# Self attention: the value matmuls of a group one head later

**Profiler page.** The page is one execution under the profiler, slowest core; times in us unless marked ns, Lnnn a source line. Parts: engine busy times, 40 slices in busy tenths (PEclk is TensorE's granted clock), DMA queues, the critical chain, the costliest instruction groups (busy, mean ns, idle before and its releaser), DMA issues. The chain is left out here.

```text
span 1295.1 us, 26530 instructions
## 1 busy us (share of the span) xinstructions
PE 1078.3 (83%) x8602; PEld 746.6 (58%) x8602; DVE 697.0 (54%) x3341; ACT 604.6 (47%) x1521; POOL 480.5 (37%) x728
## 2 busy tenths in 40 slices
PE   6999787899949999989996868885769999962883
PEld 4777565677615666664444746884543444541773
DVE  7667384233368677645464650114748888755012
ACT  3554466333358676534222423332653666631553
POOL 4767426143317445531005464442020000067343
PEclk8999799899979999999996966997775999975887
DMA  9789701231179970010830033662050222005533
GB/s 250 223 231 175 199 18 50 83 99 42 39 112 125 164 110 2 2 56 27 165 72 2 2 109 113 169 175 96 16 157 21 59 67 69 22 21 166 144 96 103
DMA packets 141862, 124.60 MB, mean 96 GB/s; under 512 B 14014, under 2 KB 116832, under 8 KB 141736
## 3 DMA queue, kind: packets, MB, share of 16 engines
q1 hardware_dynamic: 130584, 106.77, 35.9%
q0 software_dynamic: 7168, 12.83, 3.0%
q10 hardware_dynamic: 3984, 3.42, 0.8%
HBM read 88.12 MB, written 37.70 MB: 97 GB/s over the span
## 5 line engine op out<-in xcount | busy, mean ns | idle before, releaser
L955 ACT ACTIVATE L_Z<-L_Z,L_nmx 128x154 f32<-128x154 f32 x256 | 105.1, 413 | 43.2 <-DVE L_nmx L1002 43.1
L3483 DVE CUSTOM_DVE_ANT_0 L3s_masked<-L3s_psS,L3s_trilw 128x512 f32<-128x512 f32 (+3 forms) x256 | 109.7, 486 | 24.0 <-PE L3s_psS L3310 23.5
L325 POOL TENSOR_TENSOR L_Z<-L_Z,L_mx 128x512 f32<-128x512 f32 x84 | 87.5, 1041 | 64.4 <-DVE L_mx L700 61.0
L3438 ACT ACTIVATE L3s_E<-L3s_psT 128x512 f32<-128x512 f32 (+1 forms) x192 | 87.7, 530 | 49.3 <-PE L3s_psT L3323 49.1
L846 POOL TENSOR_TENSOR L_Z<-L_Z,L_rin 128x488 f32<-128x488 f32 x64 | 64.0, 1000 | 102.3 <-DVE L_rin L1010 102.3
L871 PE MATMUL L_psS<-L1k_G,L_xnT 128*128 128x462 f32 x192 | 83.6, 533 | 2.6 <-DVE L_nmx L1002 1.4
L700 DVE CUSTOM_DVE_ANT_0 L_Z<-L_psS,L_Z 128x154 f32<-128x154 f32 x256 | 63.4, 312 | 31.5 <-PE L_psS L381 30.2
L1002 DVE CUSTOM_DVE_ANT_0 L_Z<-L_psS,L_mask 128x154 f32<-128x154 f32 x256 | 67.7, 312 | 11.7 <-PE L_psS L871 11.0
L556 ACT ACTIVATE L_E<-L_psT 128x512 f32<-128x512 f32 x84 | 46.4, 596 | 54.8 <-PE L_psT L394 54.8
L1020 DVE COPY L_PT<-L_psT 122x512 f32<-122x512 f32 x64 | 43.6, 681 | 40.2 <-PE L_psT L881 39.4
L3310 PE MATMUL L3s_psS<-L3s_KS,L3s_QS 72*128 72x512 bf16 (+3 forms) x256 | 55.4, 333 | 7.5 <-PEq L3296 4.6
(11 more groups left out here) (626 smaller groups left out, 2811.9 us busy)
## 6 DMA issues: line engine op xcount, KB each, us to landing
L_Z<-in_fside_Bx16xSxS SPq DMA_DIRECT2D x16, 1232.0 KB, 6.9
L2f_w<-in_L_ffn_W SPq DMA_DIRECT2D x39, 256.0 KB, 2.7
slotsL<-empty SPq DMA_DIRECT2D x1, 8320.5 KB, 74.3
L3f_w<-in_L_ffn_fc_w SPq DMA_DIRECT2D x32, 256.0 KB, 3.8
L0f_w<-in_L_ffn_W SPq DMA_DIRECT2D x24, 256.0 KB, 3.9
L1m_cb<-comb_rows SPq DMA_DIRECT2D x6, 1024.0 KB, 10.0
L3s_QS<-q_parts SPq DMA_DIRECT2D x144, 32.0 KB
L3s_KS<-k_parts SPq DMA_DIRECT2D x48, 96.0 KB
```

The lines of the kernel that those rows point to most:

```text
L325: nc.gpsimd.tensor_tensor(Z[:, t % NZ, h, 0:KM_], Z[:, t % NZ, h, 0:KM_], top.broadcast_to([P, HG, KM_]), ALU.subtract).then_inc(z_ready, 1)
L955: last = nc.scalar.activation(Z[:, t % 2, h], Z[:, t % 2, h], ACT.Exp, scale=-1.0, bias=nmx[:, t % 2, h:h + 1], accum_out=sums[:, t % 2, h ...
L3438: nc.scalar.activation(E[:, g.par, h, EO[group[0]]:EO[group[0]] + wd], psT[:, k, 0:wd], ACT.Exp).then_inc(t_free, 1)
L3483: last = nc.vector.tensor_tensor_reduce(masked[:, k, at:at + wd], psS[:, k, at:at + wd], trilw[:, S - wd:S], 1.0, LOW, ALU.add, ALU.max, m ...
```

**Timings so far.**

- time, median of 3 runs: 1301.76 us (1300.82 to 1302.92)
- the profiled execution's own time, and its span: 1297.12 us, 1295.1 us
- TensorE (PE) busy over the span: 1078.3 us (83%)
- VectorE (DVE) busy over the span: 697.0 us (54%)
- ScalarE (ACT) busy over the span: 604.6 us (47%)
- 1045 to 1065 us (two steps of the self attention): PE, DVE, ACT busy: 18.93, 17.61, 13.41 us
- 1122 to 1143 us (the last two groups): PE, DVE, ACT busy: 19.28, 12.87, 14.68 us
- value matmuls (L3334), 997 to 1143 us: busy, idle before them: 46.4 us, 8.1 us until ScalarE's `L3s_E` (L3438)
- TensorE's granted clock, 1025 to 1143 us: 1.00

**Computes.**

```python
x = layer_norm(hidden_states, ln1_w, ln1_b)
q = (x @ q_w + q_b) / math.sqrt(HEAD)
k = x @ k_w + k_b
v = x @ v_w + v_b
q, k, v = (split(q), split(k), split(v))          # (b, 16, s, 8)
scores = jnp.einsum('bhqd,bhkd->bhqk', q, k)
scores = jnp.where(causal, scores, neg)
attn = jax.nn.softmax(scores, axis=-1)
ctx = jnp.einsum('bhqk,bhkd->bhqd', attn, v)
ctx = ctx.transpose(0, 2, 1, 3).reshape(b, s, D)
hidden = resid + (ctx @ o_w + o_b)
...
```

**Modification.** On TensorE, `values` is called for key tile h-1 of group g-1 at heads 1 to 3, and for key tile 3 of group g-2 at head 0; before, it was called for key tile h of group g-1 at head h. The eviction of the output bank on ScalarE moves from head 3 of a step, ahead of that head's exponentials, to head 0 of the next step, ahead of that one's. No instruction is added or left out.

```diff
--- before.py
+++ after.py
@@ -3417,8 +3417,9 @@
                         turn_maxima(g + 1)
                     if h == 2 and (g + -2).exists():
                         turn_outputs(g + -2)
-                    if (g + -1).exists():
-                        values(g + -1, h)
+                    x, j = (g + -1, h - 1) if h >= 1 else (g + -2, TB - 1)
+                    if x.exists():
+                        values(x, j)
                     if g.exists():
                         if isinstance(g.i, int) and g.r == 0 and h == 0:
                             pe.wait_ge(sa.ones_in, 64)
@@ -3452,8 +3453,8 @@
                         if not isinstance(x.i, int) or x.r >= 2:
                             act.wait_ge(max_in[x.par], x.i * 32 + 16 * (x.r // 2))
                         nc.scalar.copy(MT[:, x.par], psM[0:3 * HG].bitcast(BF)[:, 0:S]).then_inc(tm_done, 1)
-                    if h == 3 and (g + -1).exists():
-                        x = g + -1
+                    if h == 0 and (g + -2).exists():
+                        x = g + -2
                         act.wait_ge(av_full, x.n(1, 3))
                         act.wait_ge(to_full, x.n(1, 1))
                         nc.scalar.copy(OG, psO[:]).then_inc(og_done, 1)
```

**After the run.** New time over old: 1.0051, so slower.

The changed kernel is slower: the ratio of its time to that of the kernel before is 1.0051, with a 95% interval of 1.0039 to 1.0064, which is 5 to 8 us. The medians are 1309.0 us (42 runs, 1298.82 to 1314.34) against 1301.81 us (42 runs, 1293.37 to 1307.44); single runs of one kernel differ by more than the effect, so the rows of a step say more than any one time.

A forecast was written before the change was run, and what follows sets the result against it. The prediction took a loop over VectorE, 9.81 us a step, to bound the kernel. Thirteen steps (+5.6 us) and the last two groups (-1.7 us) gave +3.9 us or a little less: 1305.4 us, range 1299.5 to 1308.5.

The forecast's parts named there:

- main mechanism: Steady steps: key tile 0 replaces key tile 2 in TensorE's part of the loop over VectorE, +5.6 us over thirteen steps.
- The wait for ScalarE ahead of key tile 0: Steady steps: TensorE's 0.54 us wait lies beside VectorE's stretch; removing it only makes TensorE wait at the second head's scores.
- each loop grows by 0.43 us: Steady steps, turning of maxima to last scores: tile 0 (1.07 us) stands where tile 2 (0.64 us) stood.
- The last two groups: End of the self attention, without scores: waits of 1.08 and 0.64 us ahead of tile 0 go, -1.7 us.

**Why the prediction held, and the term it left out.**

The prediction was 1305.4 us, slower by about 3.9 us. The direction and the main mechanism held; the size did not: the ratio of 1.0051 puts the kernel at 1301.76 * 1.0051 = 1308.4 us, 0.1 us inside the range of 1299.5 to 1308.5 us, and the median of its runs, 1309.0 us, is just beyond it. That it fell inside, with one term left at nothing, is in part luck.

The main cause of the outcome is that the change lengthens a loop that was already the limit. In each step the last head's scores on TensorE start VectorE's maxima; VectorE works without a gap through them, the division, the cutting of the maxima into bf16 parts (two casts and two subtractions) and the next first head's maxima; only then can the second head's scores be finished, and from there TensorE works back to the next last head's scores. This loop was the step of 9.81 us and is now 10.46 us, of which 0.43 us are the place of key tile 0 and 0.22 us a VectorE cast beside a copy on GpSimd. Eleven steps, from the fourth turning of the maxima to the fifteenth, took 108.2 us and now take 116.9 us; 1.6 us of that belong to one step in which TensorE's granted clock fell, and the other 7.2 us are 0.65 us a step. The two steps ahead of these show no clean difference, as the granted clock rose from 0.50 to 1.00 within them, 17.7 us behind the first turning before and 21.0 us behind it now.

- The wait for ScalarE ahead of key tile 0 (0.54 us in a steady step) was judged to be off the path. It was: the kernel before with key tile 0 put behind the shifted scores, so that it waits for nothing, still has steps of 9.80 us and a ratio of 1.0013 (0.9984 to 1.0042). Had TensorE with its waits been the limit, the step would have been near 9.3 us.
- Key tile 0 (1.07 us) was to replace key tile 2 (0.64 us) in TensorE's part of the loop, +0.43 us in each of thirteen steps, 5.6 us. That part measured 5.05 us, up from 4.63 us. And with key tile 0 put ahead of the second head's scores, where TensorE would otherwise wait, the step fell to 9.75 us and the kernel was level with the one before (ratio 1.0003, 0.9986 to 1.002), the eviction still in its new place.
- The step that failed is "each loop grows by 0.43 us". It took VectorE's part as unchanged, and that part grew by 0.23 us. The change also delays the last value matmuls of a group, and with them GpSimd's copy of the next group's values that waits for them. The copy used to run beside VectorE's maxima and did not slow them; now it starts 0.01 us ahead of the second cast of the maxima, and the cast takes 0.40 us instead of 0.17 us. With the copy made to wait until the maxima are turned, the cast took 0.17 us again and the step 10.24 us. The second cast was slowed in 11 of the 16 cuttings, which at 0.22 us is 2.4 us; the predicted 3.9 us and these make 6.3 us, within the 5 to 8 us of the interval.
- The last two groups, with their waits of 1.08 and 0.64 us ahead of key tile 0, were to give 1.7 us. In the changed kernel's trace these waits are gone: the last two turnings of the maxima are 8.96 us apart and were 10.02 us, and the 13th and 14th turnings of outputs 9.05 us and were 9.75 us, together 1.8 us, at a granted clock of 1.00 throughout. With the copy made to wait it was also 1.8 us up to the last turning of outputs (36.0 us from the last but one turning of the maxima, 37.8 us in the kernel before). In the one profile of the changed kernel 1.5 us of it were lost again there: TensorE's granted clock fell to 0.50 at about 1159 us, and the last group's key tile 0 took 1.88 us and the routing's matmuls behind it 1.89 us, where with the copy made to wait, at 1.00, each took 1.06 us. Whether other runs of the changed kernel lose it as well is open.

On the collision, the Trainium skill says in "SBUF — State Buffer", section "Who interferes with whom", that VectorE and GpSimd share one pair of SBUF ports, that a cast whose operands meet certain conditions can take it, and that whichever comes second is blocked until the first is done. The trace agrees in so far as a cast that began 0.01 us after the copy, and another that began 0.14 us after it, both ended 0.03 us after the copy's end, while maxima that read scores from PSUM (0.55 us for 384 columns) took no longer beside the same copy than without it. That it is the ports, and not something else that both engines use, was not tried.

**What to carry to other kernels.**

A wait named by the profile is worth removing only if it lies on the loop that sets the step: follow the step from one event to the same event a step later, and ask what the engine would meet next without the wait. When matmuls move, see which of them stand between the event that releases the other engine and the one that waits for it; here key tile 0 cost nothing where TensorE would otherwise have waited, and its full 0.43 us a step behind that point. A move also shifts what waits for the moved work, as GpSimd's copy here, and a short operation of another engine can be hit by it, as VectorE's cast was (0.17 to 0.40 us).

**What was not expected of the hardware.**

A copy of 0.38 us on GpSimd slowed a VectorE cast of 16 elements per partition from 0.174 to 0.395 us, and not the maxima out of PSUM that it ran beside before.

In the one profile of the changed kernel, TensorE's granted clock fell once within the steady steps. Busy times by stretch in that kernel (us, then busy time and instructions of PE, PEld, DVE, ACT and POOL, granted clock, DMA share, GB/s):

```profile
1085.00:1087.70 2.70, 1.78 (x14) 0.80 (x13) 2.63 (x12) 1.80 (x4) 0.36 (x1) 1.00 0.36 95
1087.70:1091.20 3.50, 3.50 (x22) 1.33 (x22) 1.56 (x8) 1.30 (x3) 0.00 (x0) 0.52 0.36 99
1091.20:1097.00 5.80, 5.80 (x59) 3.10 (x57) 4.34 (x21) 3.46 (x8) 0.00 (x0) 0.99 0.02 6
```

At 0.52, close to the lower level of 1.2 GHz, that step took 12.07 us instead of 10.46 us. TensorE had waited for VectorE just before (0.62 and 0.30 us), but it waits so in every step, and the clock stayed at 1.00 in the others; nor did it fall in the steady steps of the kernel with GpSimd's copy made to wait, where these waits are 0.40 and 0.30 us. What made it fall is open. These 1.6 us are part of the difference between the two profiled spans, and no term of the sum above. Nor is it settled that the clock has no share in the measured loss: its mean was 0.889 over the runs of the changed kernel and 0.893 over 19 runs of the kernel before, but 0.889 too with key tile 0 put ahead of the second head's scores, which was level with the kernel before.
